# Cross-attention and FFN on one core: key tables, mask rows and the softmax division moved from DMA round trips to TensorE and the other engines

**Profiler page.** How to read it: one execution, slowest core, us unless ns; L and a number is a source line. 1 busy time by engine, 2 the same in 40 slices (tenths; PEclk the granted TensorE clock), 3 DMA queues, 4 the chain that set the end, 5 groups by cost and what they waited for, 6 DMA issues and landing times.

```text
span 275.9 us, 3715 instructions
## 1 busy us (share of the span) xinstructions
PE 204.5 (74%) x1105; PEld 149.5 (54%) x1105; DVE 145.1 (53%) x324; ACT 115.8 (42%) x199; POOL 74.3 (27%) x72
## 2 busy tenths in 40 slices
PE   1591048749986764493499999597999998979991
PEld 0550033435432321282287868475676987978991
DVE  1988224724711533255543536486265786687564
ACT  1764011022772434332259654066955367018600
POOL 7557130030030000004304206222222644262020
PEclk9998558656998895769569999799999999999997
DMA  7999949941799876939410367311343321011011
GB/s 200 353 343 267 323 112 128 215 81 46 221 217 196 283 144 132 166 105 231 107 54 26 74 151 143 115 44 59 85 119 99 123 77 38 0 40 38 0 40 38
DMA packets 28348, 36.09 MB, mean 131 GB/s; under 512 B 7937, under 2 KB 15433, under 8 KB 28313
## 3 DMA queue, kind: packets, MB, share of 16 engines
q1 hardware_dynamic: 26616, 32.80, 47.5%
q10 hardware_dynamic: 1713, 3.05, 4.2%
HBM read 22.14 MB, written 11.41 MB: 122 GB/s over the span
## 4 chain that ended last, share of the span: by engine, by line
DMA 33%; PE 29%; SPq 13%; DVE 11%; issue 10%; POOL 2%; ACT 2%; POOLq 0%; ACTq 0%; DVEq 0%
DMA Mq<-qD 6%; DMA kD<-kl 6%; DMA rD<-rsd 5%; DMA nD<-nmx 4%; PE W L704 4%; PE W L706 3%; PE W L705 3%; DMA Sq<-mD 3%; DMA pD<-pvq 3%; PE T L657 3%; DMA rsB<-rD 3%; PE M L637 2%; DVE xn L1014 2%; DMA qD<-ql 2%; PE W L718 2%
## 5 line engine op out<-in xcount | busy, mean ns | idle before, releaser
L799 ACT ACTIVATE PT<-T 77x512 f32<-77x512 f32 x64 | 35.4, 589 | 27.8 <-PE T L657 27.6
L927 DVE TENSOR_REDUCE mx<-M 128x6 f32<-128x462 f32 (+1 forms) x48 | 26.3, 578 | 33.5 <-PE M L637 33.0
L657 PE MATMUL T<-Sq,KS 128*77 128x512 f32 x64 | 25.1, 456 | 16.5 <-DMA Sq<-nD 8.7
L718 PE MATMUL W<-w2h,hh 128*128 128x256 f32 x128 | 36.8, 287 | 0.6 <-issue 0.6
L719 PE MATMUL W<-w2l,hh 128*128 128x256 f32 x128 | 36.4, 285 | 0.0
L721 PE MATMUL W<-w2h,hl 128*128 128x256 f32 x128 | 36.4, 284 | 0.0
L637 PE MATMUL M<-KM,Mq 128*128 128x234 f32 (+1 forms) x96 | 23.2, 355 | 13.3 <-DMA Mq<-qD 9.1
L637 PEld LDWEIGHTS M<-KM,Mq 128*128 128x128 f32 (+1 forms) x96 | 17.3, 230 | 25.8 <-DMA Mq<-qD 12.6
L704 PE MATMUL W<-x2h,w1h 128*128 128x512 f32 x64 | 26.7, 417 | 5.1 <-DVE x2l L979 4.8
L1083 POOL TENSOR_TENSOR hl<-hr,hh 128x512 fp32r<-128x512 f32 x12 | 16.1, 1346 | 41.3 <-ACT hh L844 41.3
L840 ACT ACTIVATE hr<-W,cols 128x512 f32<-128x512 f32 x32 | 21.8, 682 | 12.2 <-PE W L706 7.7
(11 more groups left out here) (100 smaller groups left out, 365.4 us busy)
## 6 DMA issues: line engine op xcount, KB each, us to landing
Sq<-qD SPq DMA_DIRECT2D x48, 128.0 KB
pD<-pvq SPq DMA_DIRECT2D x16, 256.0 KB, 3.7
xin<-in_x_dram SPq DMA_DIRECT2D x4, 512.0 KB, 8.0
qD<-qh SPq DMA_DIRECT2D x8, 256.0 KB, 4.1
qD<-ql SPq DMA_DIRECT2D x8, 256.0 KB, 4.8
num<-pD SPq DMA_DIRECT2D x8, 256.0 KB
rsB<-rD SPq DMA_DIRECT2D x8, 256.0 KB
Mq<-qD SPq DMA_DIRECT2D x4, 384.0 KB, 5.3
```

Source lines behind the costliest of these rows:

```text
L657: e.matmul(T[(nth[step] - 1) % 2][0:TK, :], KS[:, b, h, :], Sq[:, h % 8, :], start=True, stop=True).then_inc(st_made, 1)
L718: e.matmul(y, hh[:, f, q:q + 128], w2h[:, f * E:(f + 1) * E], start=(f == 0), stop=False)
L799: e.activation(PT[:, m % 6, :], T[m % 2][0:TK, :], ACT.Exp).then_inc(exped, 1)
L927: e.tensor_reduce(mx[:, n, 6 * s:6 * s + w], M[(nth[step] - 1) % 2][:, 0:w * KP].rearrange("p (h t) -> p h t", t=KP)[:, :, 0:TK], AX_X, AL ...
```

**Starting point.**

| what | value |
|---|---|
| median of three runs | 277.13 us (274.57 to 277.2) |
| profiled execution, its own time | 277.77 us |
| profiled execution, span | 275.9 us |
| busy: PE, weight loads | 204.5, 149.5 us |
| busy: DVE, ACT, POOL | 145.1, 115.8, 74.3 us |
| moved by DMA | 36.09 MB in 28348 packets |

**Reference program.**

```python
# cross-attention of layernorm(x) on the context
q = (x @ Wq + bq).reshape(Bx, Tq, num_heads, d)
k = (y @ Wk + bk).reshape(Bx, Tkv, num_heads, d)
v = (y @ Wv + bv).reshape(Bx, Tkv, num_heads, d)
att = scale * jnp.einsum('bthd,bThd->bhtT', q, k)
att = att * mask - 10000000000.0 * (1.0 - mask)
att = jax.nn.softmax(att, axis=-1)
out = jnp.einsum('bhtT,bThd->bthd', att, v).reshape(Bx, Tq, Emb)
return out @ Wo + bo
# FFN of layernorm(x), expert 0 only
h = relu(tgt @ w1[0] + b1[0]); x = tgt + h @ w2[0] + b2[0]
return (x - mean) * jax.lax.rsqrt(var + LN_EPS) * gamma + beta
# both are added to the residual
x = x + xattn(layernorm(x), ...)
x = x + ffn(layernorm(x), ...)
```

**Change tried.** Four things are rewritten. The key tables are made on PE: 0/1 selection matrices pick each head's rows of the high and low keys into PSUM, and ACT and DVE copy them into `KM` and `KS`. The mask rows of the first two chunks are copied into `Mq` and `Sq` by ACT, DVE and POOL; for the last two chunks `mD` and its two loads stay. The weighted sums of four heads are transposed on PE (`weigh`), divided by DVE straight out of PSUM, and transposed back by halves (`attn`). The negative maxima go from SBUF to `Sq` and the queries' high part from SBUF to `Mq` without scratch; the scratch copy of the queries for `Sq` gets three parts (high, low, high) and is read back with one transfer instead of three. The table of the maxima is turned in two halves. The weights are loaded in four parts, the heads' order in `smax` and the PSUM banks are assigned anew, and the planned times of all engines (the order of their steps) are new.

```diff
 # TensorE
+                elif kind == "keys":
+                    r, g, to = a
+                    t = K3[nth[step] - 1]
...
+                    for j, h in enumerate(range(r, 8, 3)):
+                        o = t[0:64, 2 * TK * j:2 * TK * (j + 1)]
+                        high = kh[:, g, :, :].rearrange("p b t -> p (b t)")
+                        e.matmul(o, single[0:TK, 8 * g + h, :], low[0:TK, :, :].rearrange("p b t -> p (b t)"),
+                                 start=True, stop=False)
+                        if to == "KM":
+                            i = e.matmul(o, once[:, h, :], high, start=False, stop=True)
+                        else:
+                            e.matmul(o, twice[:, h, :], high, start=False, stop=False)
+                            i = e.matmul(o, once[:, h, :], kl[:, g, :, :].rearrange("p b t -> p (b t)"),
+                                         start=False, stop=True)
+                    i.then_inc(keys_made, 1)
+                elif kind == "weigh":
+                    c, k = a
+                    e.wait_ge(pv_copied, nth[step])
+                    t = take(step)
+                    for n in range(4):
+                        i = e.transpose(t[:, n * 128:(n + 1) * 128], pvq[:, k % 2, n * 128:(n + 1) * 128], ident)
+                    i.then_inc(w_turned, 1)
+                elif kind == "attn":
+                    c, g = a
+                    e.wait_ge(weighed, nth["weigh", c, 2 * g + 1])
+                    t = take(step)
+                    for n in range(4):
+                        i = e.transpose(t[:, n * 128:(n + 1) * 128], at[:, n, g * 128:(g + 1) * 128], ident)
+                    i.then_inc(a_turned, 1)
 # VectorE
-                elif kind == "invert":
-                    e.reciprocal(rsd[:, g, :], den[:, g, :]).then_inc(inverted, 1)
...
-                    e.tensor_tensor(num[:, g, :], num[:, g, :], rsB[:, :], ALU.mult).then_inc(a_scaled, 1)
+                elif kind == "weigh":
...
+                    e.reciprocal(rq[:, k % 2, :, :], t[:, :, :, D]).then_inc(inverted, 1)
...
+                    e.tensor_tensor(at[:, :, 64 * k:64 * k + 64].rearrange("p n (j d) -> p n j d", d=D), t[:, :, :, 0:D],
+                                    rq[:, k % 2, :, :].unsqueeze(3).to_broadcast([P, 4, 4, D]), ALU.mult).then_inc(weighed, 1)
+                elif kind == "mslot":
+                    e.tensor_copy(Mq[0:QR, s, :], mT[:, 0:512].bitcast(F32)).then_inc(ms_static, 1)
 # ScalarE
-                    e.dma_start(Mqf[0:QR, :, :], first.unsqueeze(1).to_broadcast([QR, 6, 512])).then_inc(ms_static, 16)
-                    e.dma_start(Sqf[0:QR, :, :], first.unsqueeze(1).to_broadcast([QR, 8, 512])).then_inc(sq_static, 16)
...
+                    e.copy(Mq[0:QR, s, :], mT[:, 0:512].bitcast(F32)).then_inc(ms_static, 1)
 # GpSimd
+                elif kind == "sslot":
+                    e.tensor_copy(Sq[0:QR, s, :], mT[:, 0:512].bitcast(F32)).then_inc(sq_static, 1)
 # SyncE
-                    e.dma_start(kD[0, g * P:(g + 1) * P, :, :], kh[:, g, :, :].bitcast(F32)).then_inc(k_out, 16)
...
-                elif kind == "keys":
...
-                    e.dma_start(Mqf[QR:QR + 48, 0:4, :],
-                                qD[c][0, 0:192, :].rearrange("(s r) n -> r s n", r=48)).then_inc(ms_ld, 16)
...
-                    e.dma_start(nD[c], nmx[:, :].bitcast(F32)).then_inc(nmx_out, 16)
+                    for r in (0, 2):
+                        e.dma_start(qd[:, r, :, :], qh[:, g, :].bitcast(F32)).then_inc(q_out[g], 16)
...
+                    e.dma_start(qd[:, 1, :, :], ql[:, g, :].bitcast(F32)).then_inc(q_out[g], 16)
...
+                    for j in range(2):
+                        e.dma_start(Mqf[QR:P, 2 * g + j, :],
+                                    qh[48 * j:48 * j + 48, g, :].bitcast(F32)).then_inc(ms_ld[g], 16)
...
-                    for r, l in ((0, 0), (1, 0), (2, 1)):
-                        q = QR + D * r
-                        e.dma_start(Sqf[q:q + D, s:s + 4, :], qq[l]).then_inc(sq_ld[u % 2], 16)
+                    e.dma_start(Sqf[QR:P, s:s + 4, :],
+                                qD[c][4 * k:4 * k + 4].rearrange("h r d n -> (r d) h n")).then_inc(sq_ld[u % 2], 16)
...
-                    e.dma_start(Sqf[MR:QR, s:s + 4, :], nD[c][4 * k:4 * k + 4, :]).then_inc(sq_ld[u % 2], 16)
+                    e.dma_start(Sqf[MR:QR, s:s + 4, :], nmx[s:s + 4, k // 2, :].bitcast(F32)).then_inc(sq_ld[u % 2], 16)
...
-                    e.dma_start(pD[c][4 * k:4 * k + 4, :, :], pvq[:, u % 2, :]).then_inc(pv_out[u % 2], 16)
...
-                    e.dma_start(num[:, g, :], pD[c][8 * g:8 * g + 8, 0:D, :]).then_inc(num_ld[g], 16)
...
-                    e.dma_start(rsB[:, :], rD[c][8 * g:8 * g + 8, :].unsqueeze(1).to_broadcast([8, D, 512])
-                                ).then_inc(rsb_ld, 16)
```

More of the change, by code:

```diff
@@ L141, in members @@
 def members(kind):
-    if kind in ("consts", "ctx", "rows", "crow", "bqk", "mask", "splitwo", "late", "maskm", "masks"):
+    if kind in ("consts", "ctx", "rows", "crow", "bqk", "mask", "splitwo", "lowid", "statics", "maskm", "masks"):
         return [[(kind,)]]
-    if kind in ("kproj", "values", "keys"):
+    if kind in ("kproj", "values"):
         return [[(kind, i) for i in range(2)]]
+    if kind == "keys":
+        return [[(kind, r, g, to) for r, to in ((0, "both"), (1, "both"), (2, "KM"), (2, "KS")) for g in range(2)]]
+    if kind == "late":
+        return [[(kind, i) for i in range(3)]]
+    if kind in ("ksid", "mslot", "sslot"):
+        return [[(kind, i) for i in range({"ksid": 4, "mslot": 6, "sslot": 8}[kind])]]
     if kind == "split":
         return [[(kind, w, k) for w in (1, 2) for k in range(4)]]
-    if kind in ("quadq", "quadm", "pv"):
+    if kind in ("quadq", "quadm", "pv", "weigh"):
         return [[(kind, c, k) for k in range(4)] for c in range(NC)]
-    if kind in ("qproj", "gather", "invert", "spread", "attn", "alow"):
+    if kind in ("qproj", "qload", "mxt", "attn"):
         return [[(kind, c, g) for g in range(2)] for c in range(NC)]
@@ L155, in members @@
     if kind == "smax":
-        return [[(kind, c, n, s) for n in range(4) for s in range(3)] for c in range(NC)]
+        return [[(kind, c, n, s) for s in (0, 2, 1) for n in range(4)] for c in range(NC)]
     if kind == "st":
@@ L169, in pool_takes, with timetable @@
     return step[2] % 2 == 1 and step[1] < NC - 1
[L172 to L174 removed]
+def timetable(engine):
+    times = {}
     for kind, text in TIMES[engine].items():
@@ L177, in walk @@
             steps = [s for s in steps if has_part(engine, s)]
-            entries += zip(map(float, row.split()), steps)
-    return [step for _, step in sorted(entries, key=lambda e: e[0])]
+            times.update(zip(steps, map(float, row.split())))
+    return times
+def walk(engine):
+    times = timetable(engine)
+    return sorted(times, key=lambda step: times[step])
 def has_part(engine, step):
+    if step[0] == "keys":
+        return step[3] != {"ACT": "KS", "DVE": "KM"}.get(engine)
+    if step[0] == "mslot":
+        return (step[1] < 3) == (engine == "DVE")
     if step[0] == "low":
@@ L188, in has_part @@
     return True
-KINDS = ("consts", "ctx", "rows", "crow", "kproj", "bqk", "mask", "values", "keys", "split", "splitwo", "late", "maskm",
-         "masks", "norm", "scale", "turn", "xbias", "qproj", "qload", "smax", "mxt", "quadq", "quadm", "st", "pv", "gather",
-         "invert", "spread", "attn", "alow", "proj", "scale2", "turn2", "bias2", "ffn1", "low", "ffn2", "result", "root",
-         "finish")
+KINDS = ("consts", "ctx", "rows", "crow", "kproj", "bqk", "mask", "values", "lowid", "ksid", "mslot", "sslot", "keys", "split", "splitwo", "statics",
+         "late",
+         "maskm", "masks", "norm", "scale", "turn", "xbias", "qproj", "qload", "smax", "mxt", "quadq", "quadm", "st", "pv",
+         "weigh", "attn", "proj", "scale2", "turn2", "bias2", "ffn1", "low", "ffn2", "result", "root", "finish")
 def ordinals():
@@ L215, in dram @@
             return nc.dram_tensor(name, shape, dt, kind="Internal").ap().bitcast(F32)
-        kD = dram("kD", (2, E, 2, TK))
-        bD = dram("bD", (2, H, 2, TK))
         mD = dram("mD", (QR, 1024))
-        qD = [dram(f"qD{c}", (2, E, 512)) for c in range(NC)]
-        nD = [dram(f"nD{c}", (H, 512)) for c in range(NC)]
-        pD = [dram(f"pD{c}", (H, 32, 512), F32) for c in range(NC)]
-        rD = [dram(f"rD{c}", (H, 512), F32) for c in range(NC)]
-        cst = sb("cst", [P, 160])
+        qD = [dram(f"qD{c}", (H, 3, D, 512)) for c in range(NC)]
+        cst = sb("cst", [P, 164])
         ident = cst[:, 0:128]
         headrow = cst[:, 128:160].rearrange("p (g h) -> p g h", g=2)
+        keep = cst[:, 160:163]
+        ones = cst[:, 163:164]
         cols = sb("cols", [P, 14])
@@ L260, in build, with early @@
         mx = sb("mx", [P, 4, H])
-        nmx = sb("nmx", [H, 512], F32R)
+        nmx = sb("nmx", [8, 2, 512], F32R)
```

(185 more changed lines are left out.)

203 lines of the change are left out of this document (76 added, 127 removed), and 185 rows, old and new, of the table TIMES.

**Effect.** New time over old: 0.9099, so faster.

The changed kernel takes 251.56 us (median of four runs, 250.34 to 253.97) against 277.16 us for the kernel before in the same session: a ratio of 0.9099, 95% interval 0.9004 to 0.9193. Times are medians of all executions, while ratios compare only the fast ones, those within 1.5% of a kernel's fastest; beside four of the experiments only three of the seven executions of the kernel before were fast, with a median of 275.69 us where that of all seven is 277.47. The profiled execution spans 250.3 us instead of 275.9.

What follows compares the result with a forecast made beforehand. Bound by DMA round trips up to 138 us, then by TensorE. 275.9 - 14 - 18 - 5 + 10 = 249 us of span, about 251 with the 1.9 us over span, rounded to 250; range 239 to 264 us.

Steps and rivals of the forecast that it cites:

- First scores 14 us earlier, near 31 us: Start of the kernel: keys made on PE, query tables and weights still by DMA; first scores near 31 us, minus 14.
- the 15.5 us write of the low keys: First 44.5 us: the first scores wait for the key tables, whose path holds this 15.5 us write.
- 18 us of idle time gone from the middle, 5 from the late part: Middle 93.5 us: 18 of 30.9 us PE idle gone; last 138 us: 5 of 14.4 idle gone, without later normalising trips.
- 10.6 us for the negative maxima: Chain of waits after the first scores: a 10.6 us round trip that the change removes, part of 18.7 us idle.
- 8.1 for the inverted sums: Chain of waits after the first scores: an 8.1 us round trip that the change removes, part of 18.7 us idle.
- 96 transposes for 19 us, half of it hidden: plus 10: Added PE transposes: about 19 us, from 32 taking 6.4 us; half in time PE idles anyway, so plus 10.
- The sum: Whole kernel: 275.9 - 14 - 18 - 5 + 10 = 249 us of span, about 251 us of time.
- The clock: Middle stretch, mean granted clock 0.79: some idle time removed raises the low clock, so about 251 is rounded to 250.
- The way to the other side: Order doesn't fit: transposes wait ahead of ready matmuls, 19 us in full plus equal stalls, about 281 us; slower 0.03.

**Why the prediction was right.**

**The outcome.** 250 us was predicted, with 239 to 264 as range, and 251.56 measured. The main cause of the 25.6 us: SyncE's queue and the DMA engines no longer hold back transfers that TensorE waits for. Three of the change's pieces were measured, each worth 9 to 11 us. With the key tables alone put back on DMA the changed kernel took 260.7 us, with the mask rows of the first two chunks alone put back 260.4, and with the division alone taken into the kernel before it took 266.6 against 275.7. The figure for the key tables includes the place that they were given in SyncE's order, behind the queries; neither they nor the mask rows were taken into the kernel before alone.

**First scores 14 us earlier, near 31 us.** Right: 44.5 us became 29.5. The reason given was too narrow. The prediction took the 15.5 us write of the low keys as the length of a round trip. With the key tables on DMA again, but the mask rows copied by engines and some 1.2 MB of weights, biases and rows of `x` issued later, these writes landed in 1.7 to 2.0 us: the 15.5 us were queueing. With the mask rows alone put back, loads of 96 KB in that stretch landed in 8.5 us instead of 3.4, so these 2.2 MB were part of what was in front. The prediction gave the copies of the mask rows no term of their own, and at the end they are worth as much as the key tables. At the first scores the key tables put back cost 11.7 us and the mask rows 3.4, together about the 15.0 that the change gained there.

**18 us of idle time gone from the middle, 5 from the late part.** Half right. From the first score matmul to the first FFN matmul the time fell by 15.5 us (93.4 to 77.9), with 14.7 us less idle PE, and PE's idle time from the first FFN matmul to the last fell from 8.4 to 4.4 us. The prediction got the 18 by counting two pieces of the chain of waits, 10.6 us for the negative maxima and 8.1 for the inverted sums, as idle time of TensorE. That reading is wrong: TensorE worked for 7.7 of the 10.6 us and for 2.1 of the 8.1, so that 8.9 us of the 18.7 were idle. Of the two round trips the one for the inverted sums carries the gain: with the division alone on TensorE the stretch from the first matmul of the second scoring (`st`) to the first FFN matmul fell from 71.4 to 60.2 us, and idle PE in it to 11.3 us, where the whole change has 11.1. TensorE's waits for the maxima fell there from 8.7 to 0.7 us, though their round trip was still in place. Taking that trip out of the kernel before alone, together with the scratch trip of the maximum pass's queries, left the kernel 3.75% slower, as the next chunk's normalised rows then waited for the direct loads: TensorE's wait for these rows rose from 17.9 to 31.7 us. The trips of the division cost more than their landing times, because loads for other chunks stood behind them on an in-order queue: the last chunk's queries left at 108.2 us in the kernel before, and at 99.3 with the division on TensorE.

**96 transposes for 19 us, half of it hidden: plus 10.** Size too high, share too low, and the product near: the transposes are 15.0 us of busy PE, and doing each of them a second time added 10.6 us to their busy time and 6.9 us to the kernel's. If the first set shows at the end by the same share, which no run measured, it costs 9.8 us.

**The sum.** The prediction took 14 us off the start and, with the transposes paid, 13 off the rest (-18 -5 +10), which gave a span of 249 us. Measured were 15.0 and 10.6 (-1.6 -13.9 +4.9), a span of 250.3. That the totals agree to within 1.3 us is in part luck: the start was right without the mask rows, which have no term, and the middle was right although half of its term was not idle time of TensorE.

**The clock.** The prediction rounded down for a higher clock in the middle. That happened: from the first `st` matmul to the first FFN matmul the granted clock rose from 0.83 to 0.91, and PE did 38 more instructions there in the same busy time. What the clock alone gave was not measured.

**The way to the other side.** The prediction named an order of steps that doesn't fit the chip, with 281 us. The change's order fits. How real the danger is was measured: the same kernel with the projection and FFN steps 12 us later in the order, and one transposing step of the division 2.6 to 4 us later, took 282.0 us. So the new order is a condition of the gain, but not the gain itself, as the division alone gained 9 us in the old order too.

**What to carry to other kernels.**

A long wait for a small transfer is not the price of that transfer: look at what was issued before it, on any queue, and what the in-order queue that issues it was waiting for. Nor is a piece of the chain of waits all idle time of TensorE: what it worked in that stretch has to be taken off. Taking a chain of dependent trips off such a queue also frees the transfers listed behind it, and transposes on TensorE can pay for it where part of them falls into its own waits. In a kernel with a fixed order of steps, putting a piece back measures the order as much as the piece; doing the piece alone on the old kernel, and moving the order alone, tell them apart, as long as the piece brings no new waits of its own, as the direct loads did.

**What the runs showed of the hardware.**

- Issuing has a price of its own. A transfer from SBUF to SBUF over 48 partitions occupied SyncE's queue for 0.58 us in the median, the loads of the same table from scratch in the kernel before 0.37 to 0.44 us; with the mask rows in flight three issues took 2.2 to 3.1 us each, where in the changed kernel the longest in that stretch took 2.3.
- The same 77 KB writes of the keys landed in 15.2 us in the median behind the mask rows and some 1.2 MB of other loads, and in 1.7 us with neither in front. The mask rows alone took 96 KB loads from 3.4 to 8.5 us.
- TensorE's clock follows what it did before. In the kernel before it did no matmul from 25 to 35 us; the matmuls of the next five microseconds ran at a granted clock of 0.50, its lower level of 1.2 GHz. This agrees with the Trainium skill, page "TensorE: Matmul & The Clock Gate", section "Part 1: The HAM clock gate": the throttled state is the default, and activity releases it. In the trace TensorE was busy for 3.6 of the four microseconds from 40 to 44 us, and the granted clock of the next four was 1.00. The stretches as the profile shows them (columns as in the cuts above):

```profile
25.00:30.00 5.00, 0.00 (x0) 0.00 (x0) 4.21 (x12) 0.00 (x0) 1.77 (x2) 0.62 1.09 264
30.00:35.00 5.00, 0.00 (x0) 0.00 (x0) 0.00 (x0) 0.00 (x0) 0.63 (x2) 0.50 0.93 333
35.00:40.00 5.00, 1.97 (x8) 1.57 (x8) 1.38 (x4) 1.17 (x2) 2.49 (x2) 0.50 0.36 71
40.00:44.00 4.00, 3.58 (x4) 1.18 (x4) 0.00 (x0) 0.37 (x1) 0.00 (x0) 0.59 1.09 166
44.00:48.00 4.00, 3.07 (x14) 1.96 (x14) 2.61 (x5) 0.80 (x2) 0.00 (x0) 1.00 1.07 129
```
